# Front stage of an adaLN block: casting loads, the value shift and the order inside the slots rearranged

### Which function is being tuned?

```python
# per core: x is (2048, 1024), c is (1024,)
sa, ca, ga, sb, cb, gb = six rows of silu(c) @ wmod
h = layernorm(x) * (1 + ca) + sa
q, k, v = split(h @ w_qkv)
q_phi, k_phi = elu(q @ proj) + 1, elu(k @ proj) + 1     # 8 heads, 64 features
s = q_phi . k_phi                                        # window of 7 positions
attn = (sum over the window of s * v) / (sum of s + 1e-8)
x = x + ga * (attn @ w_out + b_out)
h = layernorm(x) * (1 + cb) + sb
xn = h / norm(h) * sqrt(1024) * gamma_x
# then: 4096 slots, softmax both ways, gelu MLP of every slot, combination,
# x + gb * (...)    -- this part is not touched by the change
```

### What does the change do?

The casting loads: the x loads of tiles 2 and up are issued once the third quarter of the value weights is in, and the loads of the second half of `sa`, of the key weights, the query weights and the gate weights each wait for a count of normed tiles (4, 6, 8, 10, 12, 13, 15). The turning of a normed tile comes one iteration later in the value loop. The adding of the late value shift to the seven first value tiles goes from one run of seven ahead of the features to one per slot in slots 0 to 6. In each slot the denominators come first on ScalarE, and one exponential replaces two; the features and the projection's halves alternate on TensorE. The second norm has two buffers for `a_t` and three for `h_t`, its square pass and xn's turning come one slot later, and there are 23 slots.

```diff
@@ -25,7 +25,7 @@
...
 NA = 17
-NS = 22
+NS = 23
 QT = 122
...
@@ -304,13 +308,13 @@
...
         trash = n_bf[0]
-        TL = 13
+        TL = 14
         sa_rep = e_all[:, 0:512].bitcast(BF16)
...
         s_sb = [s_all[:, i * 1024:i * 1024 + 8 * QT] for i in range(2)]
-        a_t = ah[:, 0:D]
-        h_t = [ah[:, D:2 * D], ah[:, 2 * D:3 * D]]
+        a_t = [ah[:, 0:D], ga_row[:]]
+        h_t = [ah[:, D:2 * D], ah[:, 2 * D:3 * D], bv_row[:]]
         rz_e = [rz_f[:, i * 488:(i + 1) * 488] for i in range(2)]
...
@@ -392,16 +396,15 @@
...
                 e.dma_start(ident_bf[:], dr["ident_bf"][:]).then_inc(id_in, 16)
-                for n in range(4):
-                    e.dma_start(xr[n][:], dr["x"][n * 128:(n + 1) * 128, :]
-                                ).then_inc(xr_in[n], 16)
-                e.wait_ge(wv_in[3], 16)
-                for n in range(4, NT + 4):
-                    e.wait_ge(n_ok, n - 3)
+                for n in range(NT + 4):
+                    if n == 2:
+                        e.wait_ge(wv_in[2], 16)
+                    if n >= 4:
+                        e.wait_ge(n_ok, n - 3)
                     t = n % NT
...
                                 ).then_inc(xr_in[n % 4], 16)
-                    if n == 8:
+                    if n == 15:
                         for dst, src in ((mask, "mask"), (ones_bf, "ones_bf"),
...
@@ -434,16 +437,23 @@
...
                                 dr["wv"][:, p * 2048:(p + 1) * 2048]).then_inc(wv_in[p], 16)
-                for h in range(2):
+                def load_shift(h):
                     e.dma_start(sa_w[:, h * 4096:(h + 1) * 4096], dr["wmod"][0, h]
                                 ).then_inc(sa_in[h], 16)
-                for p in range(4):
-                    e.dma_start(wkT[:, p * 2048:(p + 1) * 2048],
-                                dr["wkT"][:, p * 2048:(p + 1) * 2048]).then_inc(wk_in, 16)
+
+                def load_half(dst, src, h, done):
+                    for p in (2 * h, 2 * h + 1):
+                        e.dma_start(dst[:, p * 2048:(p + 1) * 2048],
+                                    dr[src][:, p * 2048:(p + 1) * 2048]).then_inc(done, 16)
+
+                def load_gate(h):
+                    e.dma_start(ga_w[h], dr["wmod"][2, h].rearrange("p (k n) -> p k n", n=1024)
+                                ).then_inc(ga_in[h], 16)
 
...
                         e.wait_ge(g_ev, G_NO[("bv", 1)] + 1)
+                        e.wait_ge(g_ev, G_NO[("v", BVI, 1)] + 1)
                     e.tensor_tensor(v_at(i, 0, D), v_at(i, 0, D), bv_row[:], ALU.add
...
@@ -467,33 +477,45 @@
...
 
-                def modulate(s):
+                def scale_rows(s):
                     t = s - 4
...
                     e.wait_ge(a_ok, t + 1)
+                    if t == 2:
+                        e.wait_ge(vb_ok, BVI + 1)
+                    if t >= 3:
+                        e.wait_ge(xn_ok, t - 2)
+                        e.wait_ge(sqh_ok, t - 2)
+                    e.tensor_scalar(h_t[t % 3], a_t[t % 2], rs[:, 2 * s:2 * s + 1], 1.0,
+                                    ALU.mult, ALU.mult).then_inc(ar_ok, 1)
+
+                def shift_rows(s):
+                    t = s - 4
                     if t == 0:
                         e.wait_ge(g_ev, G_NO[("cs", 3)] + 1)
-                    if t >= 2:
-                        e.wait_ge(xn_ok, t - 1)
-                        e.wait_ge(sqh_ok, t - 1)
-                    e.tensor_scalar(h_t[t % 2], a_t, rs[:, 2 * s:2 * s + 1], 1.0,
-                                    ALU.mult, ALU.mult).then_inc(ar_ok, 1)
                     e.wait_ge(ar_ok, t + 1)
-                    e.tensor_tensor(h_t[t % 2], h_t[t % 2], sbr, ALU.add).then_inc(h_ok, 1)
+                    e.tensor_tensor(h_t[t % 3], h_t[t % 3], sbr, ALU.add).then_inc(h_ok, 1)
 
...
                     e.wait_ge(rs_okf, s - 3)
-                    e.tensor_scalar(v_at(t, 0, D), h_t[t % 2], rs[:, 2 * s + 1:2 * s + 2],
+                    e.tensor_scalar(v_at(t, 0, D), h_t[t % 3], rs[:, 2 * s + 1:2 * s + 2],
                                     2.0 ** 20, ALU.mult, ALU.mult).then_inc(xn_ok, 1)
 
-                e.wait_ge(col_mm, 1)
-                for p in range(4):
-                    e.dma_start(wqT[:, p * 2048:(p + 1) * 2048],
-                                dr["wqT"][:, p * 2048:(p + 1) * 2048]).then_inc(wq_in, 16)
+                load_shift(0)
+                e.wait_ge(n_ok, 4)
+                load_shift(1)
                 for h in range(2):
-                    e.dma_start(ga_w[h], dr["wmod"][2, h].rearrange("p (k n) -> p k n", n=1024)
-                                ).then_inc(ga_in[h], 16)
+                    e.wait_ge(n_ok, 6 + 2 * h)
+                    load_half(wkT, "wkT", h, wk_in)
+                for h in range(2):
+                    e.wait_ge(n_ok, 10 + 2 * h)
+                    if h == 0:
+                        e.wait_ge(col_mm, 1)
+                    load_half(wqT, "wqT", h, wq_in)
+                for h in range(2):
+                    e.wait_ge(n_ok, 13 + 2 * h)
+                    load_gate(h)
                 e.wait_ge(f_mm, 8)
...
@@ -504,8 +526,6 @@
...
                 load_row(3)
-                for i in range(BVI + 1):
-                    add_bias(i)
                 for u in range(8):
...
@@ -519,14 +539,18 @@
...
                         phi_min(*units[0])
-                    if s >= 6:
-                        to_xn(s)
+                    if s <= BVI:
+                        add_bias(s)
                     for b, u in units[1:]:
                         phi_min(b, u)
-                    if 0 <= s - 4 < TL:
-                        modulate(s)
                     if s < 3:
                         fold_out(5 + s)
+                    if 0 <= s - 4 < TL:
+                        scale_rows(s)
+                    if 6 <= s < NS - 1:
+                        to_xn(s)
+                    if 0 <= s - 4 < TL:
+                        shift_rows(s)
                     if s == 13:
...
@@ -649,8 +673,8 @@
...
                 def weighted(i):
-                    if i == 0:
-                        e.wait_ge(vb_ok, BVI + 1)
+                    if i <= BVI:
+                        e.wait_ge(vb_ok, i + 1)
                     if i >= 1:
...
@@ -724,24 +747,29 @@
...
                 for s in range(NS):
-                    for b, u in qk_at(s):
-                        qk(b, u)
+                    units = qk_at(s)
+                    attends = 1 <= s <= NA
+                    projects = 3 <= s < 3 + NT
+                    if attends:
+                        denom(s - 1, 0)
                     if s < NA:
                         scores(s)
-                    if 1 <= s <= NA:
-                        denom(s - 1, 0)
+                    if attends:
                         weighted(s - 1)
-                    if 3 <= s < 3 + NT:
+                        denom(s - 1, 1)
+                    if units:
+                        qk(*units[0])
+                    if projects:
                         project(s - 3, 0)
-                    if 1 <= s <= NA:
-                        denom(s - 1, 1)
-                    if 3 <= s < 3 + NT:
+                    if s >= 7:
+                        turn_xn(s - 7)
+                    for b, u in units[1:]:
+                        qk(b, u)
+                    if projects:
                         project(s - 3, 1)
...
                             row_mod(("cs", k), cs_w[k], cs_in[k], 32)
-                    if s >= 6:
-                        turn_xn(s - 6)
 
...
@@ -921,56 +949,58 @@
...
                 for s in range(NS):
-                    t1, t2 = s - 4, s - 6
+                    t1, th = s - 4, s - 5
                     units = qk_at(s)
...
                                         ALU.add, ALU.mult).then_inc(m2_ok, 1)
-                    if t2 >= 0:
-                        e.wait_ge(sqh_ok, t2 + 1)
-                        e.tensor_scalar(vq[:, 2 * s + 1:2 * s + 2], qh[:, t2:t2 + 1], QTINY,
-                                        2.0 ** 40, ALU.max, ALU.mult).then_inc(mx_ok, 1)
-                    if 0 <= t1 < NT:
                         e.wait_ge(m2_ok, t1 + 1)
...
                             e.wait_ge(g_ev, G_NO[("cs", 2)] + 1)
-                        if t1 >= 1:
-                            if t1 <= TL:
-                                e.wait_ge(ar_ok, t1)
+                        if t1 >= 2:
+                            if t1 - 2 < TL:
+                                e.wait_ge(ar_ok, t1 - 1)
                             else:
-                                e.wait_ge(h_ok, t1)
-                        e.scalar_tensor_tensor(a_t, xr[t1 % 4][:], m2[:, t1:t1 + 1], cbr,
+                                e.wait_ge(h_ok, t1 - 1)
+                        e.scalar_tensor_tensor(a_t[t1 % 2], xr[t1 % 4][:], m2[:, t1:t1 + 1], cbr,
                                                ALU.subtract, ALU.mult).then_inc(a_ok, 1)
```

(131 more changed lines are left out.)

### What did one profiled run look like?

The page is one execution under the profiler, slowest core; times in us unless marked ns, Lnnn a source line. Parts: engine busy times, 40 slices in busy tenths (PEclk is TensorE's granted clock), DMA queues, the critical chain, the costliest instruction groups (busy, mean ns, idle before and its releaser), DMA issues.

```text
span 1938.1 us, 25576 instructions; the slowest of 8 cores (1910.0 to 1938.1 us)
## 1 busy us (share of the span) xinstructions
PE 1770.2 (91%) x9010; PEld 824.8 (43%) x9010; DVE 1112.3 (57%) x1272; ACT 658.8 (34%) x1021; POOL 459.0 (24%) x302
## 2 busy tenths in 40 slices
PE   3566898488999999999999999999999999999997
PEld 1233344243444444444444444444444444444443
DVE  3356677556556576655446344634463445499992
ACT  1121377643333443430551055105510551212330
POOL 2004356310000000000139013901380138000000
PEclk9888999888888999999999999999999999999999
DMA  9937134589988999836446444644464446688831
GB/s 178 197 112 120 34 110 124 149 194 269 242 205 244 240 224 266 237 127 197 168 169 217 147 163 169 216 148 163 169 210 154 163 169 223 211 273 248 246 100 45
DMA packets 93211, 350.72 MB, mean 181 GB/s; under 512 B 7200, under 2 KB 48544, under 8 KB 75808
## 3 DMA queue, kind: packets, MB, share of 16 engines
q1 hardware_dynamic: 73552, 265.18, 41.6%
q0 software_dynamic: 19536, 83.91, 21.0%
HBM read 300.85 MB, written 94.37 MB: 204 GB/s over the span
## 4 chain that ended last, share of the span: by engine, by line
PE 71%; POOL 4%; DVE 1%; DMA 1%; issue 1%; ACT 0%; DVEq 0%; SPq 0%; POOLq 0%; ACTq 0%
PE bank L1517 20%; PE bank L1608 16%; PE bank L1508 12%; PE bank L1483 11%; PE bank L1651 11%; POOL reg_h L1387 3%; PE bank L1495 1%; DMA rm_rep<-slot_embeds 1%; DVE z_sl L1877 1%; ACT reg_h L2022 0%; POOL reg_a L1373 0%; PE bank L1627 0%; PE bank L1661 0%; POOL xn_fm L1401 0%; DVE reg_a L1749 0%
## 5 line engine op out<-in xcount | busy, mean ns | idle before, releaser
L1483 PE MATMUL bank<-xn_fm,reg_h 128*128 128x512 bf16 x1024 | 247.0, 404 | 10.5 <-ACT reg_h L2022 8.4
L1508 PE MATMUL bank<-reg_a,xn_tm 128*128 128x512 bf16 x1024 | 239.6, 395 | 0.8 <-DVE reg_s L1759 0.8
L1517 PE MATMUL bank<-xn_fm,reg_f 128*128 128x512 bf16 x896 | 199.7, 379 | 1.0 <-DVE reg_s L1759 1.0
L1483 PEld LDWEIGHTS bank<-xn_fm,reg_h 128*128 128x128 bf16 x1024 | 104.9, 103 | 146.5 <-issue 64.9
L1727 DVE TENSOR_REDUCE nmx<-reg_h 128x1 f32<-128x2048 f32 x32 | 73.2, 2286 | 160.8 <-ACT reg_h L2022 160.8
L1508 PEld LDWEIGHTS bank<-reg_a,xn_tm 128*128 128x128 bf16 x1024 | 102.0, 101 | 125.0 <-issue 43.2
L2056 ACT ACTIVATE reg_h<-m_run 128x512 bf16<-128x512 f32 x128 | 80.1, 626 | 204.3 <-DVE m_run L1805 136.3
L2022 ACT ACTIVATE reg_h<-bank,rscale_all 128x512 f32<-128x512 f32 x128 | 86.0, 686 | 165.5 <-PE bank L1483 164.2
L1517 PEld LDWEIGHTS bank<-xn_fm,reg_f 128*128 128x128 bf16 x896 | 87.6, 98 | 107.0 <-issue 1.8
L1373 POOL TENSOR_TENSOR reg_a<-xn_tm 128x2048 bf16<-128x2048 bf16 x16 | 65.1, 4070 | 280.0 <-ACT xn_tm L2056 279.9
L1816 DVE TENSOR_TENSOR m_run<-m_run,bank 128x512 f32<-128x512 f32 x64 | 44.0, 688 | 137.7 <-PE bank L1517 137.7
(11 more groups left out here) (254 smaller groups left out, 2972.6 us busy)
## 6 DMA issues: line engine op xcount, KB each, us to landing
L_sp<-reg_h SPq DMA_DIRECT2D x32, 1024.0 KB, 12.2
reg_f<-w_s SPq DMA_DIRECT2D x16, 1792.0 KB, 8.0
xr<-x SPq DMA_DIRECT2D x32, 512.0 KB, 4.5
reg_f<-w POOLq DMA_DIRECT2D x32, 512.0 KB, 12.3
reg_f<-w_s SPq DMA_DIRECT2D x8, 2048.0 KB, 9.3
xn_tm<-L_sp SPq DMA_DIRECT2D x16, 1024.0 KB, 14.6
reg_a<-L_sp SPq DMA_DIRECT2D x16, 1024.0 KB, 10.3
rm_rep<-slot_embeds SPq DMA_DIRECT2D x28, 512.0 KB, 13.2
```

The source lines that it names most:

```text
L1483: mm = e.matmul(bank[nb][:, 0:512], se_g[(i // 4) % 2][:, c:c + 128], xn_fm[:, j * N + nb * 512:j * N + (nb + 1) * 512], start=(j == 0), s ...
L1508: mm = e.matmul(bank[6 + n % 2][:, 0:512], xn_tm[:, nt * D + dt * 128:nt * D + (dt + 1) * 128], a_tm[q % 2][:, nt * 512:(nt + 1) * 512], s ...
L1517: mm = e.matmul(bank[bk][:, 0:512], lhs1(u, g_ % 2, pr, kk), rhs1[pr][:, kk * 512:(kk + 1) * 512], start=(first and kk == 0), stop=(kk == ...
```

### How fast was the old version?

| | |
|---|---|
| time before, median of 3 | 1923.57 us (1922.81 to 1925.15) |
| the profiled execution's own time | 1939.62 us |
| its span on the slowest core (core 2) | 1938.1 us |
| spans of the 8 cores | 1910.0 to 1938.1 us |
| TensorE busy | 1770.2 us, 91% |
| VectorE, ScalarE, GpSimd busy | 1112.3, 658.8, 459.0 us |
| end of the front block | about 394 us |

### Did it help?

The edit saved 2.8% of the run time.

| | before | after |
|---|---|---|
| time, lowest to highest | 1920.3 to 1925.2 us | 1866.1 to 1870.1 us |
| median | 1923.19 us | 1868.25 us |
| ratio, 95% interval | | 0.9715 (0.9697 to 0.9733) |
| profiled execution: spans of the 8 cores | 1910.0 to 1938.1 us | 1855.5 to 1864.5 us |
| TensorE busy | 1770.2 us, 91% | 1737.8 us, 93% |

The medians are 54.9 us apart. Some executions of any of these kernels fall into a slower state of the chip, in which the cores of a die show a lower clock (2161.89 us for one of the changed kernel), and are left out of all times here.

What follows compares the result with a forecast made beforehand. It took TensorE's waits in the first 390 us or so as the limit, later stages unchanged: 27 + 11 - 2 + 8 - 4 = 40 us, from 1923.6 to about 1884; predicted 1885 us, 1866 to 1909 in 8 cases of 10.

Steps and rivals of the forecast that it cites:

- the largest term: Value pass: casting loads nobody needs yet hold back x tiles; pacing them gains 27 us of TensorE's 73.1 us of waits.
- Step one: Value pass: casting loads delay x tiles; of 73.1 us waits some 20 stay, others become DMA waits, 27 us gained.
- Step two: Late value shift: seven GpSimd adds hold VectorE and delay feature evictions; spreading them gains 11 us, 2 given back.
- What is given back: Slots: 2 us lost where a spread GpSimd add holds VectorE in a slot.
- Step three: Slots past the feature products: slack and double buffers gain 8 us on waits; added slot and longer drain lose 4.
- The strongest way to the other side: Weight folding waits for late query and gate weights, eating the 27 us; added slot lengthens drain; about 1932 us; slower 0.05.

### Why was the prediction right, and where its sum was not?

The kernel was forecast at 1885 us, 40 us faster, with a range of 1866 to 1909 us; it took 1868 us, 55 us faster. Direction and places were right; the largest term was almost a third too small, and the reasoning behind it held only in part.

**The main cause of the measured gain is the value pass, with two parts of the change that need each other.** The pass ends and the features begin at 130.2 instead of 169.0 us, 38.8 of the 52.8 us that the front block gains (core 5). Before, TensorE stood still inside this pass for 19.5 us in all because its order asked for each normed tile too early, and for 25.3 us because two tiles of x came late; with the new order and the later loads none of these waits is left. With every load put back as it was, the changed kernel loses 25.2 us; with the turning of normed tiles put back one iteration, 25.6 us. On the kernel before, the new order of the loads alone gains 15.0 us and the late turning alone 11 to 14 us.

**Step one, the value pass, was forecast at 27 us and brought 38.8.** The step said that the 73.1 us of TensorE's waits for normed tiles come from casting loads that hold back the x tiles. Only two of them, 19.29 and 6.04 us, are a missing x tile inside the pass. Eleven waits of 1.77 us, 19.5 us together, come from the order: behind each window's products VectorE first evicts the product (0.69 us) and then norms the tile (0.81 us) that TensorE's order has next, and this goes on from 118 to 149 us, where DMA is busy about a quarter of the time. That the change turns a tile one iteration later was not priced at all.

Nor are the casting loads shown to be the whole cause of the 19.29 us. The tile that was missing, the tenth, had been issued by SyncE right behind its own loads of constants and `b_out`, which the change moves behind tile 15. It landed 37.7 us after its issue, 1.2 us after `b_out`, and the tile just ahead of them 16.0 us after its own. Whether it is the pacing of the casting loads that frees it, or the new place of these other loads, stays open: every run moved both together.

The step also said that others of these waits would turn into waits for DMA. They did not: TensorE was busy 20.00 of 20 us in three windows running, with DMA at 1.01 to 1.02 next to it, so both were full together. Finally some 20 us were said to lie ahead of the first products and to stay; before it was 19.19 + 6.86 + 2.18 = 28.2 us, and now it is 19.9 + 26.2 = 46.1 us. The last wait grew since x tiles 2 and up wait for the value weights, and VectorE's order has the statistics of tile 2 ahead of the norm of tile 1. The value products begin at 51.0 instead of 32.0 us on core 5, though before they then crept along with the arriving weights. Whether that costs anything was not tried.

So it is luck that the waits for normed tiles shrank by just the 27 us of the forecast (73.3 to 46.2 us on core 5): all those inside the pass went, 45 us, and those ahead of it grew by 18. What the sum left out is the rest of the 38.8 us: 3.0 us of waits for weights (4.1 to 1.1), and 8.6 us of TensorE's busy time for the same work, 90.6 us at a mean granted clock of 0.92 before and 82.0 us at 1.00 now.

A full DMA is not the same as useful DMA: before, x tiles took 15.1 us from issue to landing in the median of the first 240 us, but 3.4 us between 103 and 150 us, when the casting loads and `b_out` were through. The Trainium skill, "DMA: Bandwidth & Descriptors", section "Issuing engines are not separate DMA queues", says that transfers run on the same 16 engines and interleave whichever engine issued them. The trace agrees: SyncE's loads of x took more than four times as long while GpSimd's were under way.

**Step two, the spread adds, was forecast at 11 us less 2 given back, 9 in all, and brought 11.3 us.** With the seven adds back in one run the time rose by 11.3 us and the block's end by 13.2 us. The mechanism was read rightly: a VectorE instruction of 0.28 us lasts 15.72 us beside the run and ends with its last add, and TensorE waits 13.45 us behind it. The Trainium skill, "SBUF — State Buffer", section "SBUF: two separate sides", describes one pair of ports that VectorE, in some instructions, and GpSimd hold as an exclusive lock, so that the other blocks fully. The durations agree with a full block, though by the page's words it lasts for one whole instruction of the other engine, and here it lasted over seven. What is given back was seen too, and its size was right: with the adds spread the slots begin 15.8 us sooner but take 191.8 instead of 189.2 us, 2.6 more (core 5). Two of the seven adds take 3.11 us there instead of 2.13. TensorE's new wait of 3.2 us for a VectorE scaling of the output weights is not their price, as it is 3.3 us with the adds in one run, and missing with the adds spread over the old slots.

**Step three, the slots, was forecast at 8 us less 4 and brought 2.9 us (less than the measurement resolves) or 4.0 us in the traces.** The net was right, the parts less so, so part of that is luck. The denominators' waits fell from 12.4 to 2.1 us as meant. The 17.9 us of waits for the second norm's tiles were to shrink, and are 18.2 us: the last ones lie behind the last window, where each tile still passes through subtraction, root, scaling, square, root and scaling on VectorE, ScalarE and GpSimd with nothing else for TensorE to do. The buffers did not shorten these waits. From the first projection to the last turning of a tile the slots take 160.4 us on core 5, against 164.9 us with the old slots in the otherwise changed kernel.

**The strongest way to the other side**, paced query and gate weights landing too late for the folding, with 1932 us, did not happen: TensorE has no wait for them in the changed kernel, and the last folding product ends 0.7 us behind the last value product, as before.

The remaining 2 us between the front block's 52.8 and the 54.9 of the medians were not traced to anything.

### What carries over to other kernels?

- Split a large wait into its single occurrences before giving it a cause. 73.1 us were two stalls of 19.3 and 6.0 us for late tiles, three waits at the start, 28.2 us together, and eleven equal ones of 1.77 us, which came from the order between two engines and not from DMA.
- Two brakes in one loop can hide each other's cure: the next stage began 15 and 12 us sooner with one part alone, 39 us with both. A part that looks weak when tried alone may be half of the gain.
- Queue loads by when they are needed, the casting ones and those ahead of a needed tile on its own queue (together 25.2 us here), and ask of a long VectorE instruction on few elements what GpSimd does at that time. Double buffers and another order in a pipeline whose longest waits are its drain brought 2.9 to 4.0 us here.

### What did the runs show of the hardware that was not expected?

- A waiting VectorE instruction got no turn between seven GpSimd adds of 2.1 us each: it was held until the last of them ended, 15.72 us in all, in the kernel before and again with the run put back. Where single ones met, they took turns: in the changed kernel a VectorE scaling, begun at 177.71 us beside a GpSimd one that ended at 179.05, took 2.41 us instead of 1.21, and the GpSimd add begun at 179.00 took 3.12 instead of 2.13.
- In the 19.29 us stall the granted clock fell: it was 1.00 until 88 us, 0.50 from 92 to 112 us, which is 1.2 instead of 2.4 GHz, and 1.00 again from 114. TensorE had been idle since 87 us and worked again from 106.55. At 0.50 the turning behind the stall (8 transposes) took 1.01 instead of 0.61 us and the 16 products of the value shift 5.98 us, where 16 of their size took 3.62 at 1.00. So the stall cost more than its own length.
